# Another order of the calls on all five engines of a two-layer decoder kernel

### Which function is being tuned?

```python
# layer 0
x = x + gated_linear_recurrence(layernorm(x))       # sigmoid gates, scan over 128 rows
x = x + cross_attention(layernorm(x), ctx)          # 16 heads of 128, Wq/Wk/Wv 256x2048, Wo 2048x256
x = x + gelu_ffn(layernorm(x))                      # fp8 operands, bf16 results, hidden 1024, gated
# layer 1
x = x + retention(rmsnorm(layernorm(x)))            # 16 heads of 16, ternary weights: round(w/mean|w|)
x = x + grouped_query_attention(layernorm(x), ctx)  # 16 heads, 4 kv heads of 128, rope, keys from ctx and x
x = x + experts(layernorm(x))                       # 16 experts, top 4, and a shared one, 256->128->256
```

### Which lines change?

The same calls, with the same operations, buffers, banks and semaphores, stand in another order in each of the five lists. On SyncE the pieces load in another order; on ScalarE and VectorE the conversions of weight pieces and the small steps of the chains are placed anew; on TensorE and GpSimd the interleaving of stages is. The parts of the diff that are spoken of here:

```diff
     def _(sp):
+        rec.load(sp, 1)
         rec.load(sp, 0)
-        rec.load(sp, 1)
...
         c.load_piece(sp, WK + 1)
+        c.load_piece(sp, WK + 2)
         c.load_piece(sp, WV)
-        c.load_piece(sp, WK + 2)
...
+        c.load_rows(sp)
+        c.load_piece(sp, WQ[1])
         c.load_piece(sp, WK + 3)
         c.load_piece(sp, WQ[0])
-        c.load_piece(sp, WQ[1])
+        c.load_tables(sp)
+        c.load_piece(sp, WQ[2])
         c.load_piece(sp, WQ[3])
-        c.load_rows(sp)
-        c.load_piece(sp, WQ[2])
-        c.load_piece(sp, WO[3])
         c.load_piece(sp, FFN_IN)
+        c.load_piece(sp, FFN_IN + 1)
+        c.load_piece(sp, FFN_IN + 2)
         ret.load_weights(sp)
...
     def _(act):
...
         c.hi(act, WQ[0])
+        c.hi(act, WQ[1])
+        c.hi(act, WQ[2])
+        c.norm_hi(act, 1, 1, 1)
         c.norm_hi(act, 0, 1, 0)
-        c.hi(act, WQ[1])
+        c.hi(act, WQ[3])
...
-        moe.act_weight(act, 0, cross)
         ret.act_square(act, 0)
         gqa.act_keys(act, 2, cross)
-        moe.act_weight(act, 1, cross)
         ffn.act_round_x(act, 1)
-        moe.act_weight(act, 2, cross)
...
         gqa.act_squares(act, 1, cross)
-        moe.act_weight(act, 3, cross)
+        ffn.act_round_out(act, 1)
         gqa.act_keys(act, 4, cross)
-        ffn.act_round_out(act, 1)
         gqa.act_value(act, 5, cross)
+        moe.act_weight(act, 0, cross)
         gqa.act_queries(act, 0)
-        moe.act_weight(act, 8, cross)
-        moe.act_weight(act, 7, cross)
...
     def _(dve):
...
+        c.lo(dve, FFN_IN)
+        c.lo(dve, FFN_IN + 1)
+        c.lo(dve, WQ[3])
         cross.dve_max(dve, 0)
...
+        c.lo(dve, FFN_IN + 2)
+        c.lo(dve, FFN_IN + 3)
+        c.lo(dve, FFN_IN + 4)
+        cross.dve_reciprocal(dve, 0)
...
         c.norm_apply(dve, 0, 3)
+        ret.dve_ternary(dve, 2)
+        ret.dve_ternary(dve, 3)
+        ret.dve_ternary(dve, 4)
+        ret.dve_ternary(dve, 5)
         ret.dve_x(dve, 0)
...
         ffn.dve_cube(dve, 1, 0)
-        c.norm_apply(dve, 0, 4)
-        c.lo(dve, MOE)
         ffn.dve_inner(dve, 1, 0)
-        gqa.dve_x(dve, 0)
         ffn.dve_cube(dve, 1, 1)
-        c.lo(dve, MOE + 2)
-        c.lo(dve, MOE + 1)
...
     def _(pe):
...
+        moe.pe_down(pe, 0, 0, 1, gqa)
+        gqa.pe_mix(pe, 7)
         moe.pe_down(pe, 0, 1, 0, gqa)
-        gqa.pe_transpose(pe, 7, 0, ffn)
-        gqa.pe_project(pe, 6)
+        gqa.pe_project(pe, 7)
+        moe.pe_down(pe, 0, 1, 1, gqa)
         moe.pe_gate_up(pe, 0, 3)
-        gqa.pe_transpose(pe, 7, 1, ffn)
-        moe.pe_down(pe, 0, 1, 1, gqa)
-        gqa.pe_mix(pe, 7)
         moe.pe_down(pe, 0, 2, 0, gqa)
-        gqa.pe_project(pe, 7)
+        moe.pe_x(pe, 1, gqa)
+        moe.pe_gate_up(pe, 0, 4)
         moe.pe_down(pe, 0, 2, 1, gqa)
```

More of the change, by code:

```diff
@@ L1796, in _ @@
-        ret.load_projection(sp, 0)
+        c.load_piece(sp, FFN_IN + 5)
+        c.load_piece(sp, GQ[1])
+        c.load_piece(sp, GQ[3])
+        c.load_piece(sp, MOE + 2)
+        c.load_piece(sp, MOE + 1)
+        c.load_piece(sp, GQ[2])
+        c.load_piece(sp, MOE + 5)
+        c.load_piece(sp, MOE + 4)
+        ret.load_projection(sp, 3)
+        ret.load_projection(sp, 1)
+        ret.load_projection(sp, 0)
+        c.load_piece(sp, MOE)
+        c.load_piece(sp, MOE + 6)
+        c.load_piece(sp, MOE + 3)
@@ L1913, in _ @@
         cross.pe_job(pe, 14)
+        cross.pe_scores(pe, 3)
+        cross.pe_mix(pe, 1)
+        cross.pe_project(pe, 0)
+        cross.pe_transpose(pe, 2)
         cross.pe_job(pe, 15)
[L1915 to L1923, removed]
         cross.pe_project(pe, 1)
         cross.pe_mix(pe, 2)
+        cross.pe_scores(pe, 4)
+        cross.pe_queries(pe, 5)
         cross.pe_transpose(pe, 3)
-        cross.pe_queries(pe, 5)
         cross.pe_project(pe, 2)
@@ L2153, in _ @@
         ffn.act_inner(act, 0, 1)
-        gqa.act_value(act, 1, cross)
-        ffn.act_tanh(act, 0, 1)
-        ffn.act_linear(act, 0, 1)
-        cross.act_probs(act, 5)
-        cross.act_queries(act, 7)
-        cross.act_mix(act, 4)
-        ffn.act_round_out(act, 0)
-        cross.act_exp(act, 6)
+        cross.act_mix(act, 4)
+        ffn.act_tanh(act, 0, 1)
+        cross.act_probs(act, 5)
+        ffn.act_linear(act, 0, 1)
+        cross.act_queries(act, 7)
+        cross.act_exp(act, 6)
+        ffn.act_round_out(act, 0)
+        gqa.act_value(act, 1, cross)
         cross.act_mix(act, 5)
+        gqa.act_weight(act, 1, cross)
+        cross.act_probs(act, 6)
         ret.act_x(act, 0)
@@ L2221, in _ @@
+        moe.act_weight(act, 2, cross)
+        gqa.act_squares(act, 3, cross)
         gqa.act_mix(act, 0)
+        moe.act_weight(act, 3, cross)
+        moe.act_weight(act, 4, cross)
+        gqa.act_x(act, 1)
         moe.act_weight(act, 5, cross)
-        gqa.act_x(act, 1)
+        moe.act_weight(act, 6, cross)
         gqa.act_exp(act, 2, 0)
         gqa.act_exp(act, 2, 1)
+        gqa.act_squares(act, 4, cross)
         gqa.act_queries(act, 3)
-        gqa.act_squares(act, 4, cross)
+        gqa.act_probs(act, 1, 0)
@@ L2252, in _ @@
+        gqa.act_mix(act, 2)
+        gqa.act_squares(act, 6, cross)
+        gqa.act_exp(act, 4, 0)
+        gqa.act_exp(act, 4, 1)
+        gqa.act_queries(act, 5)
+        gqa.act_probs(act, 3, 0)
+        gqa.act_probs(act, 3, 1)
+        gqa.act_squares(act, 7, cross)
+        gqa.act_mix(act, 3)
+        moe.act_weight(act, 9, cross)
+        moe.act_weight(act, 10, cross)
         gqa.act_queries(act, 6)
@@ L2347, in _ @@
+        gqa.dve_tables(dve)
         cross.dve_max(dve, 2)
-        cross.dve_key(dve, 11)
-        cross.dve_reciprocal(dve, 1)
-        c.lo(dve, FFN_IN + 2)
+        cross.dve_max(dve, 3)
+        cross.dve_reciprocal(dve, 2)
         cross.dve_queries(dve, 4)
-        c.lo(dve, FFN_IN + 3)
+        c.lo(dve, FFN_IN + 5)
+        cross.dve_reciprocal(dve, 3)
         c.lo(dve, GK_CTX)
+        c.lo(dve, GV_CTX)
+        c.lo(dve, GK)
+        cross.dve_max(dve, 4)
         cross.dve_key(dve, 13)
@@ L2371, in _ @@
-        c.lo(dve, GV_CTX)
+        c.lo(dve, GV)
+        c.lo(dve, GQ[0])
         cross.dve_max(dve, 5)
@@ L2374, in _ @@
         c.norm_stats(dve, 0, 2)
-        ret.dve_ternary(dve, 4)
+        cross.dve_reciprocal(dve, 4)
+        cross.dve_reciprocal(dve, 5)
+        ret.dve_means(dve)
         c.norm_apply(dve, 0, 2)
-        gqa.dve_keys(dve, 0)
-        cross.dve_reciprocal(dve, 5)
-        c.lo(dve, GK)
+        gqa.dve_key(dve, 0)
+        ret.dve_ternary(dve, 0)
+        cross.dve_queries(dve, 6)
         ffn.dve_cube(dve, 0, 0)
-        ret.dve_ternary(dve, 5)
+        ret.dve_ternary(dve, 1)
         ffn.dve_cube(dve, 0, 1)
         ffn.dve_inner(dve, 0, 0)
-        cross.dve_queries(dve, 6)
+        gqa.dve_keys(dve, 0)
         ffn.dve_inner(dve, 0, 1)
+        cross.dve_max(dve, 6)
         ffn.dve_activation(dve, 0, 0)
@@ L2445, in _ @@
         ret.dve_mask(dve, 1, 1)
-        gqa.dve_rotate(dve, 3)
+        gqa.dve_reciprocal(dve, 1)
+        c.lo(dve, MOE)
         ret.dve_weighted(dve, 1)
@@ L2483, in _ @@
         c.norm_stats(dve, 0, 5)
+        gqa.dve_reciprocal(dve, 5)
+        gqa.dve_max(dve, 6)
         c.norm_apply(dve, 0, 5)
-        gqa.dve_max(dve, 6)
+        c.lo(dve, MOE + 9)
         moe.dve_x(dve, 0)
-        gqa.dve_reciprocal(dve, 5)
-        gqa.dve_rotate(dve, 7)
+        gqa.dve_add(dve, 4)
+        c.lo(dve, MOE + 10)
+        c.lo(dve, MOE + 11)
+        gqa.dve_queries(dve, 7)
+        moe.dve_route(dve, 0)
         moe.dve_silu(dve, 0, 0)
         moe.dve_product(dve, 0, 0)
+        gqa.dve_max(dve, 7)
@@ L2491, in _ @@
         gqa.dve_reciprocal(dve, 6)
-        c.lo(dve, MOE + 11)
-        gqa.dve_add(dve, 4)
-        gqa.dve_queries(dve, 7)
-        moe.dve_route(dve, 0)
         moe.dve_silu(dve, 0, 1)
+        moe.dve_product(dve, 0, 1)
+        gqa.dve_add(dve, 5)
+        c.lo(dve, MOE + 12)
         c.lo(dve, MOE + 13)
-        gqa.dve_max(dve, 7)
+        c.lo(dve, MOE + 14)
+        moe.dve_silu(dve, 0, 2)
+        c.lo(dve, MOE + 15)
+        gqa.dve_reciprocal(dve, 7)
         moe.dve_add(dve, 0, 0, 0)
-        c.lo(dve, MOE + 15)
@@ L2528, in _ @@
         moe.dve_silu(dve, 1, 1)
         moe.dve_product(dve, 1, 1)
+        moe.dve_add(dve, 0, 3, 1)
+        moe.dve_route(dve, 1)
+        moe.dve_silu(dve, 1, 2)
         moe.dve_add(dve, 0, 4, 0)
-        moe.dve_silu(dve, 1, 2)
         moe.dve_product(dve, 1, 2)
+        moe.dve_silu(dve, 1, 3)
+        moe.dve_product(dve, 1, 3)
         moe.dve_add(dve, 1, 0, 0)
```

452 lines of the change are left out of this document (200 added, 252 removed).

### What did one profiled run look like?

One profiled execution on the slowest core, in us unless ns is written; L12 is line 12 of the kernel. 1 busy time (PEld: TensorE's weight loads), 2 busy tenths in 40 slices (PEclk: granted clock), 3 DMA queues, 4 the chain that ended last, 5 costly groups with the idle time before them and its releaser, 6 DMA issues.

```text
span 250.0 us, 5381 instructions; the slowest of 8 cores (230.1 to 250.0 us)
## 1 busy us (share of the span) xinstructions
PE 226.8 (91%) x1960; PEld 175.6 (70%) x1960; DVE 175.2 (70%) x362; ACT 155.8 (62%) x424; POOL 101.4 (41%) x118
## 2 busy tenths in 40 slices
PE   0699999999989999758999999999999999989991
PEld 0447778889967997424876766577697879669980
DVE  2568987887868789899667684556747743687683
ACT  2877678988989795977774667665485441312220
POOL 6300109224840525167964499634482041111310
PEclk9999999999999999988888888888888888888887
DMA  7997898993009455191000014006400000000000
GB/s 129 301 347 249 240 349 290 310 311 142 0 3 246 156 154 186 32 261 44 3 1 3 0 35 156 0 0 169 151 0 3 0 3 0 0 3 3 21 4 21
DMA packets 8665, 27.02 MB, mean 108 GB/s; under 512 B 1088, under 2 KB 1856, under 8 KB 8512
## 3 DMA queue, kind: packets, MB, share of 16 engines
q1 hardware_dynamic: 8640, 26.68, 34.7%
HBM read 26.42 MB, written 0.26 MB: 107 GB/s over the span
## 4 chain that ended last, share of the span: by engine, by line
PE 72%; issue 10%; DVE 6%; POOL 5%; ACT 3%; DMA 2%; SPq 0%; DVEq 0%; POOLq 0%
PE ps L76 11%; PE ps L77 11%; PE ps L78 11%; PE ps L1489 7%; PE ps L1505 7%; PE ps L675 6%; PE ps L1471 3%; PE ps L535 3%; PE ps L657 3%; DMA columns<-in_columns 2%; PE ps L1033 2%; PE ps L1392 2%; PE ps L993 2%; DVE x_residual L1722 2%; PE ps L298 1%
## 5 line engine op out<-in xcount | busy, mean ns | idle before, releaser
L76 PE MATMUL ps<-xT_parts,oss_weights_then_experts 128*128 128x128 f16 x184 | 35.2, 232 | 0.0
L78 PE MATMUL ps<-xT_parts,oss_weights_then_experts 128*128 128x128 f16 x184 | 35.2, 232 | 0.0
L77 PE MATMUL ps<-xT_parts,oss_weights_then_experts 128*128 128x128 f16 x184 | 35.2, 232 | 0.0
L1687 POOL TENSOR_TENSOR retention_then_experts<-gqa_weights,retention_then_experts 128x512 f16<-128x512 f32 (+1 forms) x10 | 10.1, 1011 | 41.9 <-ACT retention_then_experts L1681 41.9
L270 DVE SCALAR_TENSOR_TENSOR oss_weights_then_experts<-staging_ring,oss_weights_then_experts 128x768 f16<-128x768 f32 (+1 forms) x23 | 23.8, 1041 | 2.6 <-ACT oss_weights_then_experts L259 2.6
L288 POOL TENSOR_TENSOR small<-small,neghalf 128x1 f32<-128x1 f32 x12 | 6.7, 561 | 44.9 <-DVE small L283 44.9
L259 ACT ACTIVATE oss_weights_then_experts<-staging_ring 128x768 f16<-128x768 f32 (+1 forms) x23 | 20.7, 916 | 2.9 <-PE ps L675 2.4
L1722 DVE SCALAR_TENSOR_TENSOR x_residual<-ps,retention_then_experts,x_residual 128x256 f32<-128x256 f32 x34 | 16.4, 484 | 7.2 <-PE ps L78 5.8
L1456 POOL TENSOR_TENSOR oss_keys_values_then_gqa<-oss_keys_values_then_gqa,keys_and_tables 128x1024 f32<-128x1024 f32 x8 | 17.0, 2126 | 10.1 <-DVE keys_and_tables L1451 10.1
L76 PEld LDWEIGHTS ps<-xT_parts,oss_weights_then_experts 128*128 128x128 f16 x184 | 19.2, 104 | 1.2 <-DVE work L508 1.0
L628 POOL TENSOR_TENSOR work<-work,small 128x512 f32<-128x512 f32 x8 | 10.1, 1256 | 24.1 <-DVE small L623 24.1
(11 more groups left out here) (258 smaller groups left out, 716.2 us busy)
## 6 DMA issues: line engine op xcount, KB each, us to landing
staging_ring<-in_piece SPq DMA_DIRECT2D x22, 512.0 KB, 9.0
staging_ring<-in_piece SPq DMA_DIRECT2D x17, 384.0 KB, 4.2
gqa_weights<-in_piece SPq DMA_DIRECT2D x8, 512.0 KB, 8.2
oss_weights_then_experts<-in_piece SPq DMA_DIRECT2D x4, 512.0 KB, 8.7
gqa_weights<-in_ret_weights SPq DMA_DIRECT2D x1, 1024.0 KB, 19.2
x_residual<-in_x SPq DMA_DIRECT2D x2, 128.0 KB, 2.9
ctxT_raw<-in_piece SPq DMA_DIRECT2D x1, 256.0 KB, 4.4
out<-x_residual SPq DMA_DIRECT2D x2, 128.0 KB, 1.7
```

The costliest lines, as they stand in the source:

```text
L76: nc.tensor.matmul(out, a[0], b[0], start=start, stop=False, skip_group_check=True)
L77: nc.tensor.matmul(out, a[0], b[1], start=False, stop=False, skip_group_check=True)
L78: return nc.tensor.matmul(out, a[1], b[0], start=False, stop=stop, skip_group_check=True)
```

### How long did it take before?

| what | value |
|---|---|
| time, median of 3 | 255.55 us (254.75 to 257.57) |
| profiled execution, span of the slowest core | 250.0 us |
| spans of the 8 cores in it | 249.3, 249.5, 230.1, 231.3, 250.0, 250.0, 230.9, 232.2 us |
| mean granted TensorE clock of these cores | 0.893, 0.890, 0.985, 0.995, 0.893, 0.894, 0.995, 0.989 |
| TensorE busy | 226.8 us (91%) |
| VectorE busy | 175.2 us (70%) |
| ScalarE busy | 155.8 us (62%) |
| GpSimd busy | 101.4 us (41%) |
| HBM read | 26.42 MB |

### What was predicted before the run?

The prediction took TensorE as the bound, so an order changes only its idle time, about 23 us. Its terms, 255.55 - 3.2 + 1 + 0.5 - 0.5, gave about 253.3 us; it predicted 253.2 us, range 248.5 to 258.0 us.

### Did it help?

New time over old: 1.0451, so slower.

| what | before | after |
|---|---|---|
| time, median of 4 runs | 255.15 us (254.39 to 257.57) | 266.63 us (265.98 to 267.08) |
| ratio | | 1.0451, interval 1.0405 to 1.0497 |
| span of the slowest core in the profiled execution | 250.0 us | 265.0 us |
| TensorE busy | 226.8 us (91%) | 236.3 us (89%) |
| VectorE busy | 175.2 us (70%) | 184.5 us (70%) |

The account below looks back on a forecast made before the run.

Parts of the forecast that it names:

- Moving the expert weights' conversions away takes back 3.2 us at 100 to 120 us: At 100 to 120 us, moving expert-weight conversions behind the second feed-forward wins the 2.66 us rotation wait and about 0.5 us.
- 1 us is lost at the head: At the start, later query-piece conversion on ScalarE and feed-forward pieces ahead of VectorE's first softmax reciprocal lose 1 us.
- Four ternary steps ahead of the retention's input lose 0.5 us.: Four ternary steps of 0.43 us on VectorE now stand ahead of the retention's input: 0.5 us lost.
- At the end 0.5 us is gained: At the end, an earlier last attention projection takes half of the 1.09 us wait at 221.36 us.
- The named way to a slower time, 258 us: VectorE stands for feed-forward pieces not landed, first probabilities and queries come 5 us later, TensorE runs dry: 258 us.

### Why was the prediction wrong?

**The main cause of the 11.5 us.** The new order as a whole makes TensorE wait more, in many places. Before, cores whose clock was not cut took 230.1 to 232.2 us; with the new order such cores took 244.2 and 247.0 us. Of the 14.1 us between the best two, 10.0 us are more idle time of TensorE (33.2 against 23.2 us) and 4.1 us longer busy time. By place of the idle time, 4.3 us fall before 100 us, 2.7 us between 100 and 140, 2.0 us up to 200 and 1.0 us behind that. By progress, 5.4 us are lost up to the end of the first cross attention, 3.3 us more up to the first unit of the grouped attention (of them 1.9 in the first feed-forward), 0.9 net over the eight units and 4.5 us from the last unit to the end, where the new order has 356 instead of 296 of TensorE's matmuls left. The largest single new wait is one of 3.3 us for the first transposed input of the cross attention, at 28 to 31 us, but undoing one part at a time did not give the loss back: with the retention mask built later, which takes that wait away or shortens it, spared cores still took 244.5 to 248.4 us; with the old lists up to 69 us and the new ones behind, the spared cores still took 241.7 to 244.5 us; with the new ones only from 140 us on, 233.9 to 236.1 us, and the time rose by 1.2% (238.67 against 235.10 us). That last run shows what the part from 140 us on costs by itself; how the rest divides between the head and the middle is read from the traces, and no run separates the two cleanly. On the chip of the comparison the slowest core of both kernels had its clock cut, which cost about 20 us before (250.0 against 230.1) and 18 us after (262.2 against 244.2), so what the comparison shows is the order's loss: 12.2 us between these two cut cores, 11.5 us between the medians.

**What set the clock.** Before, the cut cores ran at 1.00 up to some 108 us and at 0.81 from there to the end. With the new order they drop to 0.81 at about 40 us, and are at 1.00 again for the last 54 us. On one chip the new order took 264.69 us with cut cores in 6 of 6 runs, and 250.59 us with none in 4 of 4 once the retention mask was built later; the kernel before with only the mask early took 265.10 us, again with cut cores in 6 of 6 runs, where it took 236.53 us itself, with cut cores in 3 of 7. In these runs an early stall of TensorE goes with an early cut. On a chip where the old order mostly keeps its clock (235.21 us) the new one is therefore 29.5 us slower: 15.4 us remain with the mask late, and 14.1 us go with the early mask. Why the cut comes stays open. The stall does not decide it core by core, for in one execution all eight cores had a wait of 3.3 to 4.1 us at 25 to 33 us, and two of them kept their clock; the old lists up to 69 us with the new ones behind, where TensorE waits 2.57 us at 73 us, had cut cores in all 6 runs too; and a kernel with the mask and the roundings late, where it waits 6.72 us at 66 us, had them in 1 of 4. The Trainium skill, page "TensorE: Matmul & The Clock Gate", section "Seeing it yourself", describes a peak-current limiter that takes a whole die to 13/16 of the clock when three or more of its cores run dense matmuls. 13/16 is the 0.81 of these traces; but before, cores 0, 1, 4 and 5 were cut and cores 2, 3, 6 and 7 were not, which is half of either die, and there the measurement decides.

**"Moving the expert weights' conversions away takes back 3.2 us at 100 to 120 us": it took back nothing.** This was the step that carried the forecast, and it failed. The conversions were moved as said, and TensorE's wait for the rotation was 2.66 us before and is 2.82 us after on a cut core, 2.65 and 3.10 us on spared ones. What holds the rotation is no queue on VectorE but a chain: TensorE's product of the keys, four squares on ScalarE for their norms (and four for the queries'), and then six steps on VectorE. Before, on the slowest core:

```profile
105.90 0.38 PE L78 MATMUL ps<-gqa_weights,xT_parts 128*128 128x512 f16 x1
107.52 0.28 ACT L1261 ACTIVATE keys_and_tables<-ps 128x128 f32<-128x128 f32 x1
107.92 0.69 DVE L1267 TENSOR_TENSOR keys_and_tables<-ps,keys_and_tables 128x512 f32<-128x512 f32 x1
110.12 0.42 DVE L1269 TENSOR_TENSOR work<-ps,keys_and_tables 128x256 f32<-128x256 f32 x1
```

After the change, on a cut core:

```profile
121.04 0.44 PE L78 MATMUL ps<-gqa_weights,xT_parts 128*128 128x512 f16 x1
121.52 0.28 ACT L1261 ACTIVATE keys_and_tables<-ps 128x128 f32<-128x128 f32 x1 [0.33 <-PE ps L78]
...
122.72 0.28 ACT L1261 ACTIVATE keys_and_tables<-ps 128x128 f32<-128x128 f32 x1
123.12 0.69 DVE L1267 TENSOR_TENSOR keys_and_tables<-ps,keys_and_tables 128x512 f32<-128x512 f32 x1 [1.13 <-ACT keys_and_tables L1261]
...
125.32 0.41 DVE L1269 TENSOR_TENSOR work<-ps,keys_and_tables 128x256 f32<-128x256 f32 x1
```

From the end of the keys' product to the end of the rotation it is 4.3 us both times (106.28 to 110.54 us, and 121.48 to 125.73). Before, VectorE's last conversion was over at 106.94 us, a microsecond ahead of the rotation, which began as the fourth square had been read out (107.88 us); steps of the feed-forward filled VectorE up to then. Now VectorE stands idle for 1.13 us for that square. One wait of 1.2 us for a transposed input close by did go, but two others grew, from 0.3 to 2.1 us and from 0.5 to 1.6 us, and in the matching 20 us TensorE is busy for 13.36 us, where it had been for 15.06:

```profile
115.20:135.20 20.00, 13.36 (x82) 7.54 (x81) 14.98 (x34) 13.54 (x43) 9.36 (x11) 0.80 0.21 67
```

A busy share of 17.43 of 20 us was read as a queue ahead of the rotation; the releaser of the rotation's own first step should have been read.

**"1 us is lost at the head": 5.4 us were.** The load order and the early feed-forward roundings were looked at; GpSimd's list was not, and the mask's product stood there now beside the conversions. A conversion of 1.21 us took 4.66 us, and TensorE waited 3.32 us for the input behind it. Even that is not the head's whole loss: with the mask late the first cross attention still ended at 69.5 and 70.5 us (two places of the mask), against 66.0 before, since a blocked VectorE step or a late probability turned up elsewhere.

**"Four ternary steps ahead of the retention's input lose 0.5 us."** From the end of the first sequence's feed-forward to that of its retention the new order takes 19.5 us and the old one 19.8 us on spared cores. The term has no visible counterpart, and its size did not matter.

**"At the end 0.5 us is gained": 4.5 us were lost.** The wait for the last norm is gone, as said. But the stretch from the last unit of attention to the end grew from 28.4 to 32.9 us: 3.8 us of it are expert work that was done between the units before (TensorE is busy for 24.8 instead of 21.0 us there), and 0.7 us are idle time, in which TensorE waits 2.25 us for GpSimd's hidden product where it waited 0.85 us. The new lists from 140 us on, alone, cost 4 us. An earlier projection was priced by the one wait it removes, and not by what then stood alone behind it.

**The named way to a slower time, 258 us, with VectorE standing for feed-forward pieces that have not landed**, named a wait that the new order does have, but mis-sized it. On seven of the eight cores of the comparison's profile VectorE stands 0.6 to 3.0 us for such pieces, and on none before. On the spared core it is 3.1 us at 58 to 61 us, ahead of the fourth softmax's reciprocal:

```profile
61.00 0.69 DVE L266 TENSOR_SCALAR ffn_weights<-staging_ring 128x1024 fp8e4<-128x1024 f32 x1 [3.12 <-DMA staging_ring<-in_piece]
```

TensorE's waits for the probabilities came to only 1.0 us there, so this is not what made the time. Nor is it cured by rounding later: with the mask late and the roundings moved behind the softmax steps VectorE stood 8.4 us for a piece, TensorE waited 6.7 us, and the kernel took 260.4 us (before: 235.1 on that chip), with the mask late alone 251.9 us (before: 236.5). The early roundings free slots of the ring and are a help.

**The range**, 248.5 to 258.0 us, rested on the idle time that an order can win, and had no term for idle time that it can make. 10 us of new waits is 4% of this kernel. So the step that failed first is the 3.2 us that were to be won, of which nothing came; and the terms for what is lost, 1.5 us in all, had to stand for 14.1 us on spared cores.

### What carries over to other kernels?

Before a reordering is credited with a wait, follow that wait two steps back: to what released the first instruction of the group that TensorE waits for, and not to the busy share of its engine. Every list is priced, GpSimd's too, and above all where a long GpSimd instruction comes to stand beside VectorE work with two inputs in SBUF. In lists that are interleaved by hand, an early win moves everything behind it against its neighbours, and what is not done by then is done at the end, where no second stage fills the holes: count the work that is left there, and not only the waits.

### What did the runs show of the hardware?

- A VectorE conversion of 128x1024 with two SBUF inputs stands until a GpSimd instruction that reads SBUF has ended: 4.66 us instead of 1.21 beside a product of 4.33 us, 3.04 us beside a select of 2.48 us, and a step of 0.28 us took 2.96 us beside a product of 3.64 us. It works both ways: the same product took 3.64 us alone and 4.33 to 4.45 us where a conversion was under way as it began, and a step of GpSimd that elsewhere took 1.0 to 1.4 us took 4.20 us beside three conversions in a row.
- The granted clock of TensorE has a level of 0.81 between its two of 1.2 and 2.4 GHz (0.50 and 1.00), and a core stayed in it for 140 us before and for some 160 us after, but for short falls towards 0.50 behind TensorE's waits. It can come to two cores of a die and leave the other two at 1.00, and cost 18 to 20 us in these two orders. Groups of 24 products of 128x128 took 1.50 us at 1.00, 1.75 us at 0.81 and 2.46 us around 0.50.
- The level depends on small things in the order: 14 us of the program's time (264.69 against 250.59 us on one chip) hung on where one mask was built (cut cores in 6 of 6 runs, and in none of 4), while the cores that were spared did not feel it.
